# Node stages between the layers of a four-layer graph network, written out: wide activations, an in-place normalise, weights loaded in two parts

## The chip, the cores and the metric

One core of one Trainium2 chip. The metric is the device time of one launch in microseconds (us). TensorE is PE in the profile (PEld its weight loads), VectorE is DVE, ScalarE is ACT, GpSimd is POOL, SyncE is SP. A difference of less than about 0.2% can't be told from no change here.

## The reference

2048 nodes of 512 features, 32768 edges sorted by destination. Four layers, each followed by a residual and a layer norm over the features:

```python
x = _layernorm(x + L0(x, W, src, dst, edge_weight))        # x @ W.T, weighted gather, segment sum
x = _layernorm(x + L1(x, edge_attr_64, ...))   # relu(x[src] + e @ W_e + b) summed; (x + sum) @ W1, batch norm, silu, @ W2, batch norm, silu
x = _layernorm(x + L2(x, edge_attr_4, edge_attr_8, ...))   # x projected (W_up), gathered, multiplied per edge with an MLP's output, summed, projected (W_out)
x = _layernorm(x + L3(x, src, dst, deg, W_self, W_neigh, bias, gamma, beta))  # x @ W_self.T + mean of neighbours @ W_neigh.T + bias, layer norm, gamma, beta
```

All data are float32.

## The kernel before, in words

The kernel is written by hand: each engine has its own instruction queue, worked off in order, and queues wait for each other through counting semaphores (`wait_ge(sem, value)` holds up everything behind it in that queue). A node tile is 128 nodes; there are NT = 16. The nodes' state `x_res` stays in SBUF as 16 tiles of 128x512. `acc` (128x16384) is the accumulator of the edge sums, `hT` holds layer 1's hidden activations with features on the partitions, `gath[0..7]` are eight buffers of 128x512, `bank[0..7]` the eight PSUM banks, `wbuf` holds weights. Each edge layer runs 18 turns of 16 gathers: GpSimd gathers 128 rows of a node table in DRAM by an indirect DMA into one of the `gath` buffers, and issues the next when the buffer eight back is free; TensorE sums them by one-hot matmuls and VectorE adds the result into `acc`. The gathers of a layer can start only when the table is stored whole.

The helper `turns` emits a first and a last turn as straight code and a register loop (`Fori`) between; `ahead` shifts an index within such a loop.

**Stage A** is the node stage between layers 1 and 2. The second batch norm of layer 1 gives `bscale` and `bshift`. Then:

- ScalarE `act1` (line 826): for each node tile four Silus of 128x128 from `hT` into `gath[2+s]`, s the tile's parity.
- TensorE `back1` (1217): four 128x128 transposes of that into `bank[s]`.
- VectorE `back1` (1670): adds it to `x_res`, and `bn_stats`. After the loop, `bn_aggr` for all 16, one Sqrt on ScalarE (839), one reciprocal.
- VectorE `norm1` (1687): normalises each tile twice with the same numbers, once into `gath[4+s]` (1692, `L1_xn`), once into `x_res` (1695, `x_norm`).
- TensorE `uturn` (1228): four transposes into `bank[2+s]`; ScalarE `keep1` (841) copies them out; TensorE `up1` (1245): four matmuls with `wup` into `bank[4+s]`; ScalarE `up1` (852) copies them, scaled, into `gath[s]`; SyncE `up` (409) stores that to the table of layer 2.

After this the MLP of the last two half turns (`turn_ef`, `layer`, `hidden`) runs, and layer 2's edges.

**Stage B** is the node stage between layers 2 and 3. ScalarE `copy2` (911) copies a node's 128x1024 sums from `acc` into `dn[s]`; TensorE `turn2n` (1302) transposes them in eight pieces; ScalarE `turned2n` (920) copies them out to `dnT[s]`; TensorE `nodes2` (1318) does eight matmuls with `wo`; VectorE `sum2` (1752) adds `x_res`, takes the moments, ScalarE `root` gives the root, and VectorE `norm` (1559) writes the normalised tile to `x_res`. GpSimd clears `seen` when the first copy is done and the first half of `acc` when all 16 are (548 to 551). SyncE `nodes3` (437) stores each tile to layer 3's table, and when the last matmul is done loads all of layer 3's weights. VectorE (1780) waits for all of those before it makes the first one-hot of layer 3:

```python
            sp.wait_ge(sem("L2_mm"), NT)
            load(w3, a["w3"].rearrange("(k p) n -> p k n", p=P), "s_dense")
            for k, name in enumerate(("bias", "gamma", "beta")):
                load((bias3, gamma3, beta3)[k], a[name], "s_dense")
```

In layer 3's turns 1 to 16 one node tile each is also multiplied with the self weights (`own3`), between the edges' matmuls. The neighbour weights and gamma are used after the edges.

Of the kernel before, what the change touches and what calls it, by code (L numbers as in the profile page):

```python
# [24 lines left out]
P = 128  # L25
# [75 lines left out]
def build(nc, a):  # L101
    ctx = ExitStack()
    with ctx:
# [182 lines left out]
        w3 = wbuf[:, 0:4096].rearrange("p (k n) -> p k n", k=8)  # L286
        bias3, gamma3, beta3 = (wbuf[:, 4096 + D * k:4096 + D * (k + 1)] for k in range(3))
# [19 lines left out]
        def _(sp):  # L307
# [101 lines left out]
            def up(i):  # L409
                for s in range(2):  # L410
                    n = i * 2 + s
                    sp.wait_ge(sem("L1_ub"), n + 1)
                    gate(sp)
                    sp.dma_start(table[1][bass.ds(n * P, P), :], gath[s][:, :]).then_inc(sem(f"L1_st{s}"), 16)

            turns(sp, NT // 2, up)


# [18 lines left out]
            def nodes3(i):  # L437
                for s in range(2):
                    n = i * 2 + s
                    sp.wait_ge(sem("x_norm"), 2 * NT + n + 1)  # L440
                    gate(sp)
                    sp.dma_start(table[2][bass.ds(n * P, P), :], x_res[:, bass.ds(n, 1), :]).then_inc(sem("L2_st"), 16)

            turns(sp, NT // 2, nodes3)
# [13 lines left out]
        def _(pool):  # L458
# [93 lines left out]
            gather(3, table[2], "L2_st", 16 * NT, "seg")  # L552

            for n in range(NT):
# [6 lines left out]
        def _(act):  # L561
# [264 lines left out]
            def act1(i):  # L826
                for s in range(2):
                    n = i * 2 + s

                    wait(act, sem("L1_btr"), n - 1)  # L830
                    for g in range(4):
                        ins = nc.scalar.activation(gath[2 + s][:, P * g:P * g + P], hT[:, g, bass.ds(n * P, P)], ACT.Silu,
                                                   bias=bshift[:, g:g + 1], scale=bscale[:, g:g + 1])
                    ins.then_inc(sem("L1_sT"), 1)

            turns(act, NT // 2, act1)

            act.wait_ge(sem("L1_mv"), 1)
            nc.scalar.activation(nstd[:, :], nmv[:, :, 1], ACT.Sqrt, bias=eps_ln[:, :]).then_inc(sem("L1_std"), 1)

            def keep1(i, ss):
                at_n = ahead(i, ss, 2, NT // 2)
                if at_n is None:
                    return
                _, s, n = at_n
                act.wait_ge(sem("L1_utr"), n + 1)
# [5 lines left out]
            def up1(i):
                for s in range(2):
                    n = i * 2 + s
                    keep1(i, s + 1)
                    act.wait_ge(sem("L1_umm"), n + 1)

                    wait(act, sem(f"L1_st{s}"), i * 16)
                    nc.scalar.activation(gath[s][:, :], bank[4 + s][:, :], ACT.Copy, scale=P ** -0.5).then_inc(sem("L1_ub"), 1)

            turns(act, NT // 2, up1)
# [49 lines left out]
            def copy2(i, ss):  # L911
                at_n = ahead(i, ss, 2, NT // 2)
                if at_n is None:
                    return
                _, s, n = at_n
                act.wait_ge(sem("L2_acc"), NG)
                wait(act, sem("L2_ntr"), n - 1)
                nc.scalar.activation(dn[s][:, :, :], acc2[:, bass.ds(n, 1), :], ACT.Copy).then_inc(sem("L2_hs"), 1)

            def turned2n(i, ss):  # L920
                at_n = ahead(i, ss, 2, NT // 2)
                if at_n is None:
                    return
                _, s, n = at_n
# [5 lines left out]
            copy2(0, 0)  # L930
            copy2(0, 1)
            turned2n(0, 0)
            copy2(0, 2)
            turned2n(0, 1)

            def nodes2(i):
                for s in range(2):
                    n = i * 2 + s
                    copy2(i, s + 3)
                    turned2n(i, s + 2)  # L940
                    root(2, n, s)

            turns(act, NT // 2, nodes2, last=2)
# [72 lines left out]
        def _(pe):  # L1016
# [200 lines left out]
            def back1(i):  # L1217
                for s in range(2):
                    n = i * 2 + s
                    pe.wait_ge(sem("L1_sT"), n + 1)  # L1220
                    wait(pe, sem("L1_z"), n - 1)
                    for g in range(4):
                        ins = nc.tensor.transpose(bank[s][:, P * g:P * g + P], gath[2 + s][:, P * g:P * g + P], ident[:, :])
                    ins.then_inc(sem("L1_btr"), 1)

            turns(pe, NT // 2, back1)

            def uturn(i, ss):
                at_n = ahead(i, ss, 2, NT // 2)
                if at_n is None:  # L1230
                    return
                _, s, n = at_n
                pe.wait_ge(sem("L1_xn"), n + 1)
                wait(pe, sem("L1_uT"), n - 1)
                nc.tensor.transpose(bank[2 + s][:, 0:P], gath[4 + s][:, 0:P], ident[:, :])
                for m in range(3):
                    ins = nc.tensor.transpose(bank[2 + s][:, P * m + P:P * m + 2 * P],
                                              gath[4 + s][:, P:D].rearrange("p (u m) -> p m u", m=3)[:, m, :], ident[:, :])
                ins.then_inc(sem("L1_utr"), 1)

            pe.wait_ge(sem("s_wup"), 32)
            pe.wait_ge(sem("L1_ev2"), 16)
            uturn(0, 0)

            def up1(i):
                for s in range(2):
                    n = i * 2 + s
                    uturn(i, s + 1)
                    pe.wait_ge(sem("L1_uT"), n + 1)
                    wait(pe, sem("L1_ub"), n - 1)  # L1250
                    for m in range(4):
                        ins = nc.tensor.matmul(bank[4 + s][:, P * m:P * m + P], gath[6 + s][:, P * m:P * m + P],
# [618 lines left out]
```

## Time and profile before

| | us |
|---|---|
| median of 3 runs | 2715.5 (2712.83 to 2715.62) |
| profiled execution | 2714.32 |
| its span in the profile | 2712.4 |
| PE busy | 2373.4 (87%) |
| DVE busy | 2041.9 (75%) |
| POOL busy | 1645.9 (61%) |
| ACT busy | 1299.8 (48%) |

The span is what the profile covers from the first to the last instruction; all times of instructions below count from its start. The shares of busy time are averages over stages that have different limits.

### The profile page before, as it was taken

What the parts mean: (1) busy time and instruction counts of PE and PEld (TensorE: products, weight loads), DVE (VectorE), ACT (ScalarE), POOL (GpSimd) and SP (SyncE); (2) the same over time, 40 slices, a digit from 0 to 9 for tenths busy, and PEclk for the clock granted to TensorE, in tenths of its full rate; (3) what the DMA queues carried; (4) which work ended last, traced back from release to release, by engine and by line L of the source; (5) the groups of instructions that cost most, each with busy time, mean ns of one, the idle gap of its engine ahead of it and who ended that gap; (6) DMA issues with size and microseconds to landing.
All of it is one profiled execution on the core that took longest, in us unless ns stands there. A gap on an engine that the chain in (4) does not pass through costs nothing.

```text
span 2712.4 us, 49621 instructions
## 1 busy us (share of the span) xinstructions
PE 2373.4 (87%) x9340; PEld 1414.7 (52%) x9340; DVE 2041.9 (75%) x5269; ACT 1299.8 (48%) x3440; POOL 1645.9 (61%) x1731
## 2 busy tenths in 40 slices
PE   1977729999939999989997899999999977999987
PEld 0466614444426666644444677777777773333333
DVE  7599928878779999962105599999999965666648
ACT  1488823333246666551325677777777650101005
POOL 4777777777757666630002577777777616777742
PEclk9999959999969999999997899999999998999999
DMA  9422248888857777760000544544445326777751
GB/s 315 117 61 60 66 151 283 287 288 289 270 168 221 217 217 218 216 116 0 0 0 29 163 146 146 153 142 145 147 147 151 113 77 214 203 204 204 204 113 63
DMA packets 222538, 428.77 MB, mean 158 GB/s; under 512 B 100368, under 2 KB 102032, under 8 KB 222352
## 3 DMA queue, kind: packets, MB, share of 16 engines
q0 software_dynamic: 99072, 308.37, 39.0%
q1 hardware_dynamic: 117184, 109.56, 12.9%
q10 hardware_dynamic: 6224, 10.20, 1.1%
q8 instruction: 21, 0.34, 0.1%
q14 instruction: 37, 0.30, 0.0%
HBM read 363.65 MB, written 62.13 MB: 157 GB/s over the span
## 4 chain that ended last, share of the span: by engine, by line
PE 39%; DVE 20%; issue 11%; DMA 7%; DVEq 4%; ACT 2%; POOL 2%; SPq 0%; POOLq 0%; ACTq 0%
PE bank L1112 8%; PE bank L1118 6%; DMA gath<-nodes,idx 5%; PE bank L1211 4%; PE bank L1198 4%; PE bank L1179 3%; DVE dot L1718 3%; DVE acc L1746 3%; DVE dot L1713 3%; PE bank L1089 2%; DVE msg L1612 2%; DVE prod L1723 2%; PE bank L1292 1%; PE bank L1153 1%; PE bank L1354 1%
## 5 line engine op out<-in xcount | busy, mean ns | idle before, releaser
L495 POOL DMA_INDIRECT gath<-nodes,idx x576 | 563.4, 978 | 232.2 <-issue 133.0
L535 POOL DMA_INDIRECT gath<-nodes,idx x288 | 294.4, 1022 | 214.2 <-PE bank L1296 83.0
L891 ACT ACTIVATE scaled<-wbuf,slot 128x128 f32<-128x128 f32 x1152 | 364.2, 387 | 0.4 <-POOL wbuf L524 0.4
L482 POOL DMA_INDIRECT slots_by_dst<-stage_d,drow x256 | 274.3, 1072 | 115.0 <-issue 74.4
L1118 PE MATMUL bank<-gath,wbuf 128*128 128x512 f32 x576 | 295.6, 619 | 51.5 <-DVE wbuf L1511 27.0
L495 POOL DMA_INDIRECT gath<-projected,idx x272 | 261.4, 961 | 85.6 <-issue 61.2
L1294 PEld LDWEIGHTS bank<-prod,scaled 128*128 128x128 f32 x1728 | 238.4, 192 | 138.8 <-issue 138.8
L1292 PE MATMUL bank<-prod,scaled 128*128 128x512 f32 x576 | 294.6, 593 | 0.0
L1112 PE MATMUL bank<-gath,small 128*128 128x512 f32 x544 | 263.4, 602 | 10.6 <-DVE small L1508 4.4
L1528 DVE TENSOR_TENSOR acc<-acc,bank 128x512 f32 x272 | 186.8, 687 | 94.4 <-PE bank L1112 80.8
L1294 PE MATMUL bank<-prod,scaled 128*128 128x128 f32 x1728 | 239.7, 275 | 0.0
L1179 PE MATMUL bank<-msg,oh 128*128 128x512 f32 x432 | 220.5, 592 | 0.5 <-ACT msg L738 0.5
L1069 PE MATMUL bank<-of_tile,of_lane 128*128 128x272 f32 x1024 | 169.3, 307 | 56.0 <-ACT of_lane L637 55.5
L1118 PEld LDWEIGHTS bank<-gath,wbuf 128*128 128x128 f32 x576 | 96.4, 190 | 220.3 <-issue 191.5
L738 ACT ACTIVATE msg<-msg 128x512 f32<-128x512 f32 x216 | 136.4, 631 | 149.3 <-DVE msg L1612 149.3
L887 ACT ACTIVATE dot<-gath,slot 128x128 f32<-128x128 f32 x288 | 115.1, 400 | 187.0 <-DVE prod L1723 186.5
L1153 PE MATMUL bank<-we_hi,rowT 128*128 128x512 f32 x288 | 195.8, 680 | 9.7 <-DVE msg L1612 8.1
L1612 DVE TENSOR_TENSOR msg<-bank,gath 128x512 f32<-128x512 f32 x288 | 196.1, 681 | 10.5 <-PE bank L1154 7.0
L524 POOL TENSOR_SCALAR wbuf<-iota,slot 128x128 f32<-128x128 f32 x288 | 181.2, 629 | 9.4 <-PE bank L1296 0.2
L1746 DVE TENSOR_TENSOR acc<-acc,bank 128x512 f32 x288 | 183.1, 674 | 3.2 <-PE bank L1296 2.8
L1069 PEld LDWEIGHTS bank<-of_tile,of_lane 128*128 128x128 f32 x1024 | 140.5, 188 | 85.5 <-DVE of_lane L1465 56.5
L1112 PEld LDWEIGHTS bank<-gath,small 128*128 128x128 f32 x544 | 96.2, 191 | 129.9 <-issue 97.1
(244 smaller groups left out, 4902.9 us busy)
## 6 DMA issues: line engine op xcount, KB each, us to landing
acc<-slots_by_dst SPq DMA_DIRECT2D x70, 320.0 KB, 4.7
last_parts<-hidden SPq DMA_DIRECT2D x36, 512.0 KB, 3.9
gath<-nodes,idx POOLq DMA_INDIRECT x864, 3.6
slots_by_dst<-pad_d SPq DMA_DIRECT2D x1, 11520.0 KB, 35.2
hidden<-last_hi SPq DMA_DIRECT2D x72, 128.0 KB
hidden<-last_lo SPq DMA_DIRECT2D x72, 128.0 KB
stage_d<-in_edge_attr SPq DMA_DIRECT2D x32, 256.0 KB
nodes<-gath SPq DMA_DIRECT2D x32, 256.0 KB, 2.0
```

Of the source, the lines that this page charges most:

```text
L482: pool.indirect_dma_start(slots_d, bass.IndirectOffsetOnAxis(ap=drow[:, h, k:k + 1], axis=0), stage_d[:, h, k, :], None).then_inc(sem(f"s_ ...
L495: pool.indirect_dma_start(gath[k][:, :], None, source, bass.IndirectOffsetOnAxis(ap=idx[:, h, k:k + 1], axis=0))\
L535: pool.indirect_dma_start(gath[k][:, :], None, table[1], bass.IndirectOffsetOnAxis(ap=idx[:, h, k:k + 1], axis=0))\
L891: nc.scalar.activation(scaled[j % 4][:, m, :], oh2[:, k, :], ACT.Copy, scale=y[:, m:m + 1])\
L1069: ins = nc.tensor.matmul(bank[value][:, 0:ST0], of_lane[j % 4][:, value, :], of_tile[j % 4][:, :], start=isinstance(i, int) and i == 0 and ...
L1112: nc.tensor.matmul(bank[j % 4][:, :], oh[:, k, :], gath[k][:, :], start=True, stop=True)\
L1118: nc.tensor.matmul(bank[j // 2 % 4][:, :], oh[:, k, :], gath[k][:, :], start=j % 2 == 0, stop=j % 2 == 1)\
L1179: nc.tensor.matmul(bank[4 + j // 2 % 2][:, :], oh1[:, j % H8, :], msg[j % 4][:, :], start=j % 2 == 0, stop=j % 2 == 1).then_inc(sem("L1_se ...
L1292: nc.tensor.matmul(bank[b][:, :], o[:, 0, :], q[:, 1:5, :], start=first, stop=last)
L1294: nc.tensor.matmul(bank[2 + b][:, P * m:P * m + P], o[:, 1 + m, :], q[:, 0, :], start=first and m == 0, stop=False, skip_group_check=True)
L1612: v.tensor_tensor(msg[j % 4][:, :], bank[j % 4][:, :], gath[k][:, :], ALU.add).then_inc(sem("L1_add"), 1)
L1746: ins = v.tensor_tensor(at, at, bank[2 * part + b][:, :], ALU.add)
```

## The change

In stage A, ScalarE applies the Silu in place to `hT`, 128x512 at a time, 16 in all (one for four node tiles and 128 features). TensorE transposes from `hT`. The two loops of TensorE become one, with `uturn` five tiles and `up1` six tiles behind `back1`; VectorE takes aggregate, reciprocal (for four tiles at a time) and normalise into the same loop, and ScalarE takes its root for four tiles at a time. VectorE normalises each tile once, in place, and TensorE reads `x_res` instead of the copy in `gath`. In stage B, `copy2` goes, and TensorE transposes from `acc`; GpSimd clears `seen` when layer 2's sums are complete and the half of `acc` when 8 tiles are transposed. Of layer 3's loads, the self weights, bias and beta (1.5 MB) are issued by SyncE in layer 2, before its second turn, into parts of `wbuf` that are free by then; the neighbour weights and gamma (1.25 MB) in layer 3, once 64 gathered tiles are summed. All loops of these stages but VectorE's of stage B (`sum2`, `nodes2`) are straight code.

```diff
@@ addresses
-        w3 = wbuf[:, 0:4096].rearrange("p (k n) -> p k n", k=8)
-        bias3, gamma3, beta3 = (wbuf[:, 4096 + D * k:4096 + D * (k + 1)] for k in range(3))
+        w_self = wbuf[:, 2048:4096].rearrange("p (k n) -> p k n", k=4)
+        w_neigh = wbuf[:, 0:2048].rearrange("p (k n) -> p k n", k=4)
+        bias3, gamma3, beta3 = wbuf[:, 5120:5632], wbuf[:, 4096:4608], wbuf[:, 6656:7168]
@@ sync
-            turns(sp, NT // 2, up)
+            for n in range(NT):
+                sp.wait_ge(sem("L1_ub"), n + 1)
+                sp.dma_start(table[1][n * P:n * P + P, :], gath[n % 2][:, :]).then_inc(sem(f"L1_st{n % 2}"), 16)
...
             sp.wait_ge(sem("mlp_st"), 64 * HALVES)
+            load(w_self, a["w3"].rearrange("(k p) n -> p k n", p=P)[:, 0:4, :], "s_dense")
+            load(bias3, a["bias"], "s_dense")
+            load(beta3, a["beta"], "s_dense")
             with sp.Fori(1, TURNS - 1) as i:
                 stack2(i)
...
-            sp.wait_ge(sem("L2_mm"), NT)
-            load(w3, a["w3"].rearrange("(k p) n -> p k n", p=P), "s_dense")
-            for k, name in enumerate(("bias", "gamma", "beta")):
-                load((bias3, gamma3, beta3)[k], a[name], "s_dense")
+            sp.wait_ge(sem("L3_seg"), 4 * U)
+            load(w_neigh, a["w3"].rearrange("(k p) n -> p k n", p=P)[:, 4:8, :], "s_dense")
+            load(gamma3, a["gamma"], "s_dense")
@@ gpsimd
-            pool.wait_ge(sem("L2_hs"), 1)
+            pool.wait_ge(sem("L2_acc"), NG)
             pool.memset(seen[:, :, :].bitcast(F32), 0.0).then_inc(sem("s_az"), 1)
-            pool.wait_ge(sem("L2_hs"), NT)
+            pool.wait_ge(sem("L2_ntr"), NT // 2)
             pool.memset(acc[:, 0:NT * D], 0.0).then_inc(sem("s_az"), 1)
@@ scalar, stage A (act1, keep1, up1 and their loops removed)
+            def silu2(piece):
+                c, g = divmod(piece, 4)
+                at = hT[:, g, c * 512:c * 512 + 512]
+                nc.scalar.activation(at, at, ACT.Silu, bias=bshift[:, g:g + 1], scale=bscale[:, g:g + 1]).then_inc(sem("L1_sT"), 1)
+
+            def root1(c):
+                act.wait_ge(sem("L1_mv"), 4 * c + 4)
+                nc.scalar.activation(nstd[:, 4 * c:4 * c + 4], nmv[:, 4 * c:4 * c + 4, 1], ACT.Sqrt, bias=eps_ln[:, :])\
+                    .then_inc(sem("L1_std"), 1)
+
+            def keep1(n):
+                act.wait_ge(sem("L1_utr"), n + 1)
+                wait(act, sem("L1_umm"), n - 1)
+                nc.scalar.activation(gath[6 + n % 2][:, :], bank[2 + n % 2][:, :], ACT.Copy).then_inc(sem("L1_uT"), 1)
+
+            def up1(n):
+                act.wait_ge(sem("L1_umm"), n + 1)
+                wait(act, sem(f"L1_st{n % 2}"), n // 2 * 16)
+                nc.scalar.activation(gath[n % 2][:, :], bank[4 + n % 2][:, :], ACT.Copy, scale=P ** -0.5).then_inc(sem("L1_ub"), 1)
+
+            for piece in range(16):
+                silu2(piece)
+            for n in range(4, NT + 6):
+                if n % 4 == 0 and n <= NT:
+                    root1(n // 4 - 1)
+                if 5 <= n < NT + 5:
+                    keep1(n - 5)
+                if n >= 6:
+                    up1(n - 6)
@@ tensor, stage A
+            def back1(n):
+                pe.wait_ge(sem("L1_sT"), 4 * (n // 4) + 4)
+                wait(pe, sem("L1_z"), n - 1)
+                for g in range(4):
+                    ins = nc.tensor.transpose(bank[n % 2][:, P * g:P * g + P], hT[:, g, n * P:n * P + P], ident[:, :])
+                ins.then_inc(sem("L1_btr"), 1)
+
+            def uturn(n):
+                s = n % 2
+                pe.wait_ge(sem("x_norm"), NT + n + 1)
+                wait(pe, sem("L1_uT"), n - 1)
+                nc.tensor.transpose(bank[2 + s][:, 0:P], x_res[:, n, 0:P], ident[:, :])
...
+            for n in range(NT + 6):
+                if n < NT:
+                    back1(n)
+                if 5 <= n < NT + 5:
+                    uturn(n - 5)
+                if n >= 6:
+                    up1(n - 6)
@@ tensor, stage B: turn2n(n) waits for L2_acc once, and not for L2_hs
+                    at = n * 2 * D + P * k
+                    ins = nc.tensor.transpose(bank[2 * s + k // 4][:, P * (k % 4):P * (k % 4) + P], acc[:, at:at + P], ident[:, :])
@@ vector, stage A
+            def inverse1(c):
+                dve.wait_ge(sem("L1_std"), c + 1)
+                v.reciprocal(nstd[:, 4 * c:4 * c + 4], nstd[:, 4 * c:4 * c + 4]).then_inc(sem("L1_rs"), 4)
+
+            def normed1(n):
+                dve.wait_ge(sem("L1_rs"), n // 4 * 4 + 4)
+                v.tensor_scalar(x_res[:, n, :], x_res[:, n, :], nmv[:, n, 0:1], nstd[:, n:n + 1], ALU.subtract, ALU.mult)\
+                    .then_inc(sem("x_norm"), 1)
+
             for n in range(NT):
+                dve.wait_ge(sem("L1_btr"), n + 1)
+                v.tensor_tensor(x_res[:, n, :], x_res[:, n, :], bank[n % 2][:, :], ALU.add).then_inc(sem("L1_z"), 1)
+                dve.wait_ge(sem("L1_z"), n + 1)
+                step(v.bn_stats(nst[:, n, :], x_res[:, n, :]))
+                v.bn_aggr(nmv[:, n, :], nst[:, n, :]).then_inc(sem("L1_mv"), 1)
+                if n % 4 == 0 and n > 0:
+                    inverse1(n // 4 - 1)
+                if n >= 5:
+                    normed1(n - 5)
+            inverse1(NT // 4 - 1)
+            for n in range(NT - 5, NT):
+                normed1(n)
@@ vector, layer 3
-            dve.wait_ge(sem("s_dense"), 16 * 7)
+            dve.wait_ge(sem("s_dense"), 16 * 6)
```

## Rows read from the trace of the kernel before

**Rows 1.** The page's chain that ended last, its shares by engine.
```profile
PE 39%; DVE 20%; issue 11%; DMA 7%; DVEq 4%; ACT 2%; POOL 2%; SPq 0%; POOLq 0%; ACTq 0%
```

**Rows 2.** ScalarE in order of time, stage A: start, us, what, [idle before <-releaser].
```profile
1448.31 24.73 ACT L832 ACTIVATE gath<-hT,bshift,bscale 128x128 f32<-128x128 f32 x64
1473.06 1.28 ACT L839 ACT_TABLE_LOAD   x1
...
1488.82 0.60 ACT L859 ACTIVATE gath<-bank 128x512 f32<-128x512 f32 x1 [0.45 <-DMA nodes<-gath]
...
1504.93 0.60 ACT L859 ACTIVATE gath<-bank 128x512 f32<-128x512 f32 x1 [0.93 <-DMA nodes<-gath]
```

**Rows 3.** VectorE in order of time, stage B.
```profile
2174.53 1.28 DVE L1746 TENSOR_TENSOR acc<-acc,bank 128x512 f32 x2 [2.18 <-PE bank L1296]
...
2217.61 5.60 DVE L1562 TENSOR_SCALAR x_res<-wbuf,mv,rstd 128x512 f32 x1
...
2249.63 0.48 DVE L1511 TENSOR_SCALAR wbuf<-iota,slot 128x128 f32<-128x128 f32 x2 [17.72 <-DMA wbuf<-in_beta]
```

**Rows 4.** ScalarE in order of time, layer 1's wide Silus.
```profile
1330.69 11.38 ACT L808 ACTIVATE acc<-acc,bshift,bscale 128x512 f32<-128x512 f32 x16
```

**Rows 5.** TensorE in order of time, stage A.
```profile
1450.02 1.12 PE L1223 MATMUL bank<-ident,gath 128*128 128x128 f32 x4 [5.46 <-ACT gath L832]
...
1478.22 0.44 PE L1235 MATMUL bank<-ident,gath 128*128 128x128 f32 x1 [4.01 <-DVE gath L1692]
...
1479.17 0.48 PE L1235 MATMUL bank<-ident,gath 128*128 128x128 f32 x1
...
1480.08 1.99 PE L1252 MATMUL bank<-wup,gath 128*128 128x128 f32 x8
...
1481.86 0.42 PE L1235 MATMUL bank<-ident,gath 128*128 128x128 f32 x1
...
1484.71 1.06 PE L1252 MATMUL bank<-wup,gath 128*128 128x128 f32 x8
...
1485.61 0.27 PE L1235 MATMUL bank<-ident,gath 128*128 128x128 f32 x1
```

**Rows 6.** VectorE in order of time, stage A.
```profile
1451.17 0.69 DVE L1675 TENSOR_TENSOR x_res<-x_res,bank 128x512 f32<-128x512 f32 x1 [3.37 <-PE bank L1223]
1451.89 0.69 DVE L1677 BATCH_NORM_STATS2 nst<-x_res 128x6 f32<-128x512 f32 x1
...
1477.53 0.55 DVE L1692 TENSOR_SCALAR gath<-x_res,nmv,nstd 128x512 f32<-128x512 f32 x1
```

**Rows 7.** VectorE in order of time, layer 3's written-out node stage.
```profile
2643.51 0.69 DVE L1803 BATCH_NORM_STATS2 st<-gath 128x6 f32<-128x512 f32 x1
...
2644.33 0.66 DVE L1819 TENSOR_TENSOR gath<-gath,x_res 128x512 f32<-128x512 f32 x1
```

**Rows 8.** Windows: us; busy us of five engines (instructions); granted clock, DMA share, GB/s.
```profile
1450.00:1462.00 12.00, 8.92 (x32) 5.74 (x32) 9.43 (x14) 12.00 (x32) 9.05 (x1) 0.50 0.17 48
1484.20:1487.00 2.80, 2.80 (x27) 2.80 (x27) 1.72 (x4) 2.17 (x4) 0.00 (x0) 1.00 0.31 115
1515.00:1525.00 10.00, 5.65 (x12) 2.21 (x10) 1.55 (x3) 4.04 (x10) 5.86 (x8) 0.50 0.58 166
```

**Rows 9.** TensorE in order of time, stage B.
```profile
2177.05 3.56 PE L1311 MATMUL bank<-ident,dn 128*128 128x128 f32 x16 [2.82 <-ACT dn L918]
```

**Rows 10.** GpSimd in order of time, stage B.
```profile
2216.01 6.92 POOL L551 MEMSET acc<- 128x8192 f32 x1 [35.53 <-ACT dn L918]
...
2234.57 1.02 POOL L495 DMA_INDIRECT gath<-nodes,idx  x1 [11.63 <-DMA nodes<-x_res]
...
2243.39 0.95 POOL L495 DMA_INDIRECT gath<-nodes,idx  x1 [0.30 <-issue]
...
2257.53 0.94 POOL L495 DMA_INDIRECT gath<-nodes,idx  x1 [0.30 <-PE bank L1118]
```

**Rows 11.** The page's DMA issues: what, engine, count, us from issue to landing.
```profile
gath<-nodes,idx POOLq DMA_INDIRECT x864, 3.6
```

More of the change, by code:

```diff
@@ L434, in _ @@
             stack2(TURNS - 1)
[L437 to L444, printed above, removed]
-            sp.wait_ge(sem("L2_mm"), NT)
-            load(w3, a["w3"].rearrange("(k p) n -> p k n", p=P), "s_dense")
-            for k, name in enumerate(("bias", "gamma", "beta")):
-                load((bias3, gamma3, beta3)[k], a[name], "s_dense")
+            for n in range(NT):
+                sp.wait_ge(sem("x_norm"), 2 * NT + n + 1)
+                sp.dma_start(table[2][n * P:n * P + P, :], x_res[:, n, :]).then_inc(sem("L2_st"), 16)
+            sp.wait_ge(sem("L3_seg"), 4 * U)
+            load(w_neigh, a["w3"].rearrange("(k p) n -> p k n", p=P)[:, 4:8, :], "s_dense")
+            load(gamma3, a["gamma"], "s_dense")
             for n in range(NT):
@@ L824, in _ @@
             act.wait_ge(sem("L1_bn"), 2)
[L826 to L834, printed above, removed]
@@ L852, in up1 @@
[L852 to L861, printed above, removed]
+                nc.scalar.activation(gath[6 + n % 2][:, :], bank[2 + n % 2][:, :], ACT.Copy).then_inc(sem("L1_uT"), 1)
@@ L908, in _, with turned2n @@
             turns(act, TURNS, edges2)
[L911 to L924, printed above, removed]
+            def turned2n(n):
+                s = n % 2
                 act.wait_ge(sem("L2_ntr"), n + 1)
@@ L928, in turned2n @@
                     nc.scalar.activation(dnT[s][:, 4 * b:4 * b + 4, :], bank[2 * s + b][:, :], ACT.Copy).then_inc(sem("L2_nT"), 1)
[L930 to L943, printed above, removed]
+            turned2n(0)
+            turned2n(1)
+            for n in range(NT):
+                if n + 2 < NT:
+                    turned2n(n + 2)
+                root(2, n, n % 2)
             def idx3(i, hh):
@@ L1215, in _ @@
             turns(pe, 4, second1)
[L1217 to L1233, printed above, removed]
+            def back1(n):
[4 more added lines that the diff above has]
+                ins.then_inc(sem("L1_btr"), 1)
@@ L1239, in uturn, with up1 @@
                 ins.then_inc(sem("L1_utr"), 1)
+            def up1(n):
+                s = n % 2
+                pe.wait_ge(sem("L1_uT"), n + 1)
+                wait(pe, sem("L1_ub"), n - 1)
+                for m in range(4):
+                    ins = nc.tensor.matmul(bank[4 + s][:, P * m:P * m + P], gath[6 + s][:, P * m:P * m + P],
+                                           wup[:, min(m, 1), :], start=True, stop=True)
+                ins.then_inc(sem("L1_umm"), 1)
             pe.wait_ge(sem("s_wup"), 32)
@@ L1242, in _ @@
             pe.wait_ge(sem("L1_ev2"), 16)
[L1243 to L1252, printed above, removed]
-                                               wup[:, min(m, 1), :], start=True, stop=True)
-                    ins.then_inc(sem("L1_umm"), 1)
@@ L1380, in _ @@
                 for k in range(4, 8):
-                    ins = nc.tensor.matmul(bank[4 + s][:, :], dnT[s][:, k, :], w3[:, k, :], start=k == 4, stop=k == 7)
+                    ins = nc.tensor.matmul(bank[4 + s][:, :], dnT[s][:, k, :], w_neigh[:, k - 4, :], start=k == 4, stop=k == 7)
                 ins.then_inc(sem("L3_mm"), 1)
@@ L1668, in _ @@
             batch(2, hT, 4, "L1_ev2")
-            def back1(i):
-                for s in range(2):
-                    n = i * 2 + s
-                    at = x_res[:, bass.ds(n, 1), :]
-                    dve.wait_ge(sem("L1_btr"), n + 1)
-                    v.tensor_tensor(at, at, bank[s][:, :], ALU.add).then_inc(sem("L1_z"), 1)
-                    dve.wait_ge(sem("L1_z"), n + 1)
-                    v.bn_stats(nst[:, bass.ds(n, 1), :], x_res[:, bass.ds(n, 1), :]).then_inc(sem("L1_nst"), 1)
@@ L1679, in _ @@
-            turns(dve, NT // 2, back1)
-            dve.wait_ge(sem("L1_nst"), NT)
-            for n in range(NT):
-                ins = v.bn_aggr(nmv[:, n, :], nst[:, n, :])
-            ins.then_inc(sem("L1_mv"), 1)
-            dve.wait_ge(sem("L1_std"), 1)
-            step(v.reciprocal(nstd[:, :], nstd[:, :]))
-            def norm1(i):
-                for s in range(2):
-                    n = i * 2 + s
-                    wait(dve, sem("L1_utr"), n - 1)
-                    v.tensor_scalar(gath[4 + s][:, :], x_res[:, bass.ds(n, 1), :], nmv[:, bass.ds(n, 1), 0:1],
-                                    nstd[:, bass.ds(n, 1)], ALU.subtract, ALU.mult).then_inc(sem("L1_xn"), 1)
-                    dve.wait_ge(sem("L1_xn"), n + 1)
-                    v.tensor_scalar(x_res[:, bass.ds(n, 1), :], x_res[:, bass.ds(n, 1), :], nmv[:, bass.ds(n, 1), 0:1],
-                                    nstd[:, bass.ds(n, 1)], ALU.subtract, ALU.mult).then_inc(sem("x_norm"), 1)
```

64 lines of the change are left out of this document (21 added, 43 removed).

## Prediction

> **What bounds the kernel now.** I read the page's chain first [rows 1]: the whole run is spread over the edge loops, and no engine is the bound everywhere, so the change can only be judged in the two node stages that it rewrites. I then read the order in time of each engine there. Stage A, between layers 1 and 2, runs from the first narrow Silu at 1448.3 to the end of the last table eviction at 1504.93 + 0.60 = 1505.5 [rows 2]; behind it stand the MLP tail and then the gathers of layer 2, which wait for the whole table, so each us of stage A is a us of the run. It has two halves. In the first, ScalarE sets the pace: 64 narrow Silus in 24.7 us, 1.55 per node tile. In the second, a tile leaves every (1504.93 - 1488.82) / 11 = 1.46 us, and what ends ScalarE's wait is the store of the tile two before. Stage B, between layers 2 and 3, runs from VectorE's last accumulate at 2174.5 + 1.28 = 2175.8 to the first edge work of layer 3. VectorE waits 17.7 us there for the load of all layer-3 weights [rows 3], while eight gathers already lie in their buffers.
>
> **Stage A, wide activations.** Sixteen Silus of 128x512 take the place of 64 of 128x128. The same form in layer 1 took 11.4 us for 16 [rows 4], 0.71 each, so ScalarE ends at 1448.3 + 11.4 = 1459.7, not 1473.0. The first tile comes later, after four wide pieces (2.9 us): PE starts at 1451.3, VectorE at 1451.3 + 1.12 [rows 5] = 1452.4. In the first five tiles VectorE does add, statistics and aggregate: 0.72 from add to statistics [rows 6], 0.82 from statistics over the aggregate to the next instruction [rows 7], 1.54 in all. Tile 4 is through at about 1460.2. The first root needs ScalarE's table load (1.28, rows of line 839 in [rows 2]) and about 0.3: the reciprocal is done at 1461.5.
>
> **Stage A, the loop that is merged.** This is the step that decides. Before, returning activations to node rows (`back1`) and the projection for layer 2 (`uturn`, `up1`) were two loops. Now index n of TensorE's queue is: `back1(n)`, `uturn(n-5)`, `up1(n-6)`. `uturn(n-5)` waits for `x_norm` of tile n-5. VectorE's queue at index n is: add(n), which waits for `back1(n)`, statistics, aggregate, and only then `normed1(n-5)`, which gives that `x_norm`. Both queues are in order. So TensorE can't reach `back1(n+1)` before VectorE has finished its index n, and VectorE can't begin n+1 before TensorE has done `uturn(n-5)`, `up1(n-6)` and `back1(n+1)`. The distance of five tiles hides the root, but nothing of this: the two engines take turns from n = 5 to 15. What is queued behind the waiting `uturn` is exactly what VectorE needs next.
>
> One turn costs, at the clock of this stretch: VectorE 0.72 + 0.82 + 0.55 [rows 6, 7] = 2.09; to TensorE 0.14 (1477.53 + 0.55 to 1478.22); `uturn` 0.95 (1478.22 to 1479.17), `up1` 1.78 (1480.08 to 1481.86), `back1` 1.12 [rows 5], 0.03 back. Sum 6.13 us, of which TensorE works 3.85, 63%. The first `x_norm` is due at 1461.5 + 2.1 = 1463.6. Index 6 has no `up1` yet: 4.3, to 1467.9. Indexes 7 to 15 are nine turns of 6.13 = 55.2, and two reciprocals with their wait 0.5: 1523.6. Then the last root: ScalarE does it only after it has moved `up1(9)` out: 0.14 + 0.95 + 1.99 + 0.60 + 0.3, reciprocal 0.2, normalise 0.55, about 4.7: 1528.3. Now VectorE gives tiles 12 to 15 at once, and TensorE has six `up1` and five `uturn` left. The same start took 1489.4 - 1478.2 = 11.2 us for five tiles before [rows 2, 5] (slow clock, then paced by the stores); the sixth `up1` adds 1.8, less some that the pace of 1.46 takes up: 12.5. End 1528.3 + 0.1 + 12.5 = 1540.9 where it was 1505.5: **35.4 us later**. The 13 us by which ScalarE is done earlier, and the copy into gath that VectorE drops (16 x 0.55), lie inside the turns and buy nothing more.
>
> **Which clock.** That price holds if TensorE keeps its lower clock. In 1450 to 1462 it was 8.92 of 12 us busy, 74%, at a granted 0.50, which is 1.2 GHz; in 1515 to 1525 it was 57% busy at 0.50; it stood at 1.00 (2.4 GHz) from 1484.2 on, only after both its rows had been full from 1478.2 with hardly a gap [rows 5, 8]. The new turns, 63% busy after a stretch at 0.50, lie between the two that stayed slow. The Trainium skill (TensorE: Matmul & The Clock Gate, Loop structure matters more than you think) says that a VectorE copy between the matmuls of one tile and the next doesn't break TensorE's warmth; by that rule the turns run at the full clock, and the sum, an estimate by this page, is that of R1 below, against 2740 by the rows. The trace agrees only where TensorE had first been full.
>
> **Stage B.** (1) ScalarE no longer copies each 128x1024 node tile; TensorE transposes out of acc. PE starts when the last accumulate is done, 2175.9, not 2177.05: 1.1 us. If the shorter idle also keeps its clock, up to 2.8, since 16 transposes took 3.56 [rows 9] where the full clock takes half. I take 1.1: such an idle ended at the lower clock. VectorE's own loop (`sum2`, `norm`) is unchanged and had to wait for itself, not for ScalarE, so the copies taken away buy nothing further. (2) The 6.92 us memset of acc holds up one VectorE normalise: 5.60 instead of 0.55 [rows 3, 10], a stall of 5.05. Its wait changes from all 16 copies to half of the transposes, so it falls on tile 4 or 5 instead of 12, and stalls a normalise there; the time is on VectorE's path either way. Bounds -5.05 (no normalise in it) to +1.9 (the whole 6.92). I take 0. (3) The load. VectorE's wait of 17.7 goes, but the next thing is late at once: the gathers start at 2234.6 because they wait for the whole table, and one lands in about 3.6 [rows 10, 11]. What decides is when POOL, which issues one each 1.26 ((2243.39 - 2234.57) / 7), can go on. Gather 11 was issued at 2257.53; with no stop it goes at 2243.39 + 4 x 1.26 = 2248.4. Gain **9.1 us** of the 17.7, since eight were fetched ahead. From there POOL stops only 0.3 between two issues, on its own account: it paces layer 3, so this shift reaches the end. (4) The loads that are moved: self weights, bias and beta (1.5 MB) go onto SP's queue before the second turn of layer 2, with four hidden stores ahead and the next `stack2` half a turn later; neighbour weights and gamma (1.25 MB) in turn 4 of layer 3, where SP has nothing else. 2.75 MB took at most 17.7 us, so 9.7 and 8.0; eight buffers less the landing give 8 x 1.26 - 3.6 = 6.5 us of slack. If a load shut out every gather it would cost 3.2 and 1.5. So 0 to 4.7; I take 0, as the gathers use only part of the engines. (5) Straight code in place of register loops on SP, ScalarE and TensorE: 0; the waits of these engines lie on others. No row prices it alone; a whole handover takes 0.14, so 16 tiles bound it to some 2 us either way.
>
> **Sum.** Profiled execution 2714.3 (span 2712.4 and 1.9 around it; the median of the runs is 2715.5, 1.2 higher) + 35.4 - 1.1 - 9.1 = 2739.5; I say **2740**. Own range of this case 2731 to 2747: 3 us on eleven turns, the moved memset, the clock's 1.7, the loads' 4.7.
>
> **Rivals.** *R1, the turns run at the full clock.* For it: TensorE stays at 1.00 in sparse stretches after full ones, and 3.85 us of work without a gap in each turn. Against: [rows 8]. `up1` is then 0.90 (1484.71 to 1485.61), the others half of 0.95 and 1.12: turn 2.09 + 0.17 + 0.48 + 0.90 + 0.56 = 4.2. From 1463.6: 3.3 + 9 x 4.2 + 0.5 = 1505.2, root 3.4, tail 9.8: 1518.4, +12.9, and 2714.3 + 12.9 - 10.2 = 2717. A mix of clocks lies between, at 2720 to 2730. Chance 0.10. *R2, the queues don't lock* and VectorE alone paces the merged loop: 11 x 2.09 from 1461.5 gives 1484.5, and the stores' pace ends the stage near 1495.5, 10 us earlier; total 2714.3 - 10 - 10.2 = 2694, faster. It holds only if `back1(n+1)` stands ahead of `uturn(n-5)`, which the diff's order contradicts; the point from which it decides is a turn under 3.3 us. Chance 0.04. *R3, the load collides:* the transfer in layer 2 or 3 shuts out the gathers and takes 5 us or more on top of the forecast: 2745 to 2752. Against: slack and unused engines. Chance 0.06. The forecast keeps 0.80.
>
> **Numbers.** The range 2728 to 2748 holds nine tenths of the forecast's case, half of R3 and some of the mixed clocks: about 0.8. A measurement here tells 0.2%, 5.4 us, from no change. Slower by more: forecast, R3 and the mixed clocks, 0.89. Within: R1 at 2717, 0.06. Faster: R2 and a little, 0.05.
>
> **What would show it.** In stage A of the changed kernel: TensorE waits for `x_res` and VectorE for `bank`, both about 11 times, some 2.1 and 4 us each; granted clock 0.50 from 1450 to about 1530; `x_norm` every 6.1 us; last eviction near 1541. In stage B: no wait for in_beta, PE's first edge matmul 3 to 4 us after the first gather, a 5 to 6 us normalise near tile 5. I am wrong if the clock rises in the turns, or if TensorE's wait for x_res is short.

## The result and the profile after

The changed kernel takes 2727.9 us in the median of six runs (2721.7 to 2730.8) where the kernel before took 2715.6 beside it (2712.8 to 2717.2): ratio 1.0045, interval 1.0031 to 1.0058, 12 us slower. The forecast was 2740 in a range of 2728 to 2748: the direction came, the size was half of the 25 forecast, and the median lies just under the range.

The profiled execution of the changed kernel has a span of 2727.3, before 2712.4. Cut at the same events (first Silu of stage A, end of its last table eviction, first `dot` of layer 2's edges, VectorE's last accumulate, layer 3's first gather), the two spans differ so:

| stretch, us | before | after | difference | forecast |
|---|---|---|---|---|
| to the first Silu of stage A | 1448.3 | 1453.3 | +4.9 | 0 |
| stage A | 57.2 | 83.0 | +25.8 | +35.4 |
| MLP tail | 17.8 | 15.7 | -2.1 | 0 |
| layer 2's edges | 652.5 | 651.4 | -1.2 | 0 |
| stage B | 58.8 | 56.7 | -2.1 | -1.1 |
| layer 3 from its first gather | 477.8 | 467.4 | -10.4 | -9.1 |

The first line isn't the change's: code up to there is the same in all kernels of this study, and ten profiles put the first Silu anywhere from 1446.4 to 1453.8, the kernel before itself at 1448.3 and 1447.4, the changed kernel at 1453.3 and order (below), which differs from it only behind that point, at 1447.1. So a difference of a few us between two single profiles says nothing by itself; stages are compared by their own lengths. The last line needs the same care: in the three profiles that keep the old loads this stretch is 475.4 to 480.9 long (mean 478.0), in the seven with the moved loads 467.4 to 474.7 (mean 470.8). The moved loads are worth some 7.3 there, and the 10.4 of this pair is in part chance.

TensorE in order of time in stage A of the changed kernel (start, us, what, and in brackets how long it idled before and what ended that):

```profile
1472.66 0.48 PE L1194 MATMUL bank<-ident,x_res 128*128 128x128 f32 x1 [2.16 <-DVE x_res L1631]
1472.93 0.85 PE L1196 MATMUL bank<-ident,x_res 128*128 128x128 f32 x3
1473.57 1.92 PE L1205 MATMUL bank<-wup,gath 128*128 128x128 f32 x8
1475.27 1.06 PE L1187 MATMUL bank<-ident,hT 128*128 128x128 f32 x4
1478.49 0.48 PE L1194 MATMUL bank<-ident,x_res 128*128 128x128 f32 x1 [2.16 <-DVE x_res L1631]
...
1484.37 0.33 PE L1194 MATMUL bank<-ident,x_res 128*128 128x128 f32 x1 [2.23 <-DVE x_res L1631]
1484.54 0.51 PE L1196 MATMUL bank<-ident,x_res 128*128 128x128 f32 x3
1484.89 1.46 PE L1205 MATMUL bank<-wup,gath 128*128 128x128 f32 x8
1486.13 1.06 PE L1187 MATMUL bank<-ident,hT 128*128 128x128 f32 x4
1489.35 0.47 PE L1194 MATMUL bank<-ident,x_res 128*128 128x128 f32 x1 [2.16 <-DVE x_res L1631]
...
1527.24 0.33 PE L1194 MATMUL bank<-ident,x_res 128*128 128x128 f32 x1 [1.58 <-DVE x_res L1631]
```

VectorE in order of time, the same stage:

```profile
1476.37 0.69 DVE L1636 TENSOR_TENSOR x_res<-x_res,bank 128x512 f32<-128x512 f32 x1 [3.77 <-PE bank L1187]
1477.10 0.69 DVE L1638 BATCH_NORM_STATS2 nst<-x_res 128x6 f32<-128x512 f32 x1
1477.82 0.18 DVE L1639 BATCH_NORM_AGGREGATE nmv<-nst 128x2 f32<-128x6 f32 x1
1477.92 0.52 DVE L1631 TENSOR_SCALAR x_res<-x_res,nmv,nstd 128x512 f32<-128x512 f32 x1
```

These answer to [rows 5, 6]. Read the two brackets against each other: TensorE idles 2.16 for VectorE's `x_res`, VectorE idles 3.77 for TensorE's `bank`. In the whole stage TensorE has ten such waits of 2.15 to 2.59, and VectorE one of 2.06 and nine of 2.92 to 3.77. Neither is the bound; each stands while the other works. The turn is 5.83 in the first pair of rows and 4.98 in the second, where the first row of `uturn` and part of `up1` are short: 0.33 and 1.46 instead of 0.48 and 1.92. The granted clock says why, turn by turn (windows; columns as in [rows 8]):

```profile
1472.60:1478.50 5.90, 3.69 (x17) 3.29 (x17) 2.00 (x5) 1.19 (x2) 0.00 (x0) 0.50 0.13 47
...
1484.40:1489.40 5.00, 2.84 (x17) 2.44 (x17) 2.00 (x4) 1.19 (x2) 0.00 (x0) 0.60 0.14 54
...
1517.00:1522.80 5.80, 3.67 (x16) 3.27 (x16) 1.99 (x4) 1.19 (x2) 0.00 (x0) 0.50 0.12 45
...
1527.20:1532.00 4.80, 4.76 (x42) 4.76 (x43) 1.81 (x4) 3.19 (x6) 0.00 (x0) 1.00 0.37 137
```

The clock didn't stay at 0.50: cut turn by turn like this, six of the nine turns have a mean above it (0.57 to 0.74). In one of the six TensorE's rows are nearly as long as at 0.50, so that its full clock fell into idle time; the other five turns were shorter. From 1527.2 on, with TensorE busy without a gap, it stood at 1.00.

Stage B, VectorE and then GpSimd of the changed kernel, the rows that answer to [rows 3, 10], and TensorE's that answers to [rows 9]:

```profile
2222.16 0.69 DVE L1502 BATCH_NORM_STATS2 stats<-wbuf 128x6 f32<-128x512 f32 x1
...
2223.43 5.66 DVE L1517 TENSOR_SCALAR x_res<-wbuf,mv,rstd 128x512 f32 x1
...
2257.51 1.45 DVE L1466 TENSOR_SCALAR wbuf<-iota,slot 128x128 f32<-128x128 f32 x6
```

```profile
2221.88 6.93 POOL L543 MEMSET acc<- 128x8192 f32 x1 [15.04 <-PE bank L1268]
2259.91 1.02 POOL L487 DMA_INDIRECT gath<-nodes,idx  x1 [31.10 <-DMA nodes<-x_res]
...
2273.80 0.95 POOL L487 DMA_INDIRECT gath<-nodes,idx  x1 [0.30 <-PE bank L1084]
```

```profile
2203.32 1.97 PE L1268 MATMUL bank<-ident,acc 128*128 128x128 f32 x16 [1.64 <-DVE acc L1694]
```

The 17.7 us wait for the weights is gone: VectorE makes its first one-hots of layer 3 at 2257.51 with no wait in front of them, and the twelfth gather is issued 2273.80 - 2259.91 = 13.9 after the first, before 2257.53 - 2234.57 = 23.0 [rows 10]. The stall by the memset came along with it, 5.66 instead of 5.60. The first transposes of stage B now run at full clock, 1.97 instead of 3.56.

### The profile page after: what moved, and what is told of

Its sections match the earlier page's. It is cut to its first block, busy times and chain, and to the rows that moved or that the text cites. A ratio compares the mean times of both kernels' runs of the same rounds, so it can differ in the third digit from the quotient of the medians.

```text
span 2727.3 us, 49058 instructions
## 1 busy us (share of the span) xinstructions
PE 2378.6 (87%) x9340; PEld 1426.3 (52%) x9340; DVE 2033.2 (75%) x5256; ACT 1274.4 (47%) x3379; POOL 1642.4 (60%) x1731
## 4 chain that ended last, share of the span: by engine, by line
PE 40%; DVE 19%; issue 10%; DMA 8%; DVEq 3%; POOL 2%; ACT 2%; SPq 0%; POOLq 0%; ACTq 0%
PE bank L1078 7%; PE bank L1084 6%; DMA gath<-nodes,idx 6%; PE bank L1177 4%; PE bank L1164 4%; PE bank L1145 3%; DVE dot L1666 3%; DVE acc L1694 3%; DVE dot L1661 2%; PE bank L1055 2%; PE bank L1253 2%; DVE msg L1567 2%; DVE prod L1671 2%; PE bank L1255 1%; PE bank L1119 1%
## 5 line engine op out<-in xcount | busy, mean ns | idle before, releaser
L487 POOL DMA_INDIRECT gath<-nodes,idx x576 | 558.6, 970 | 245.6 <-issue 130.9
L487 POOL DMA_INDIRECT gath<-projected,idx x272 | 261.0, 960 | 87.1 <-issue 56.5
L1492 DVE TENSOR_TENSOR seen<-seen,wbuf 128x256 f32 x144 | 61.5, 427 | 141.5 <-PE bank L1084 137.9
## 6 DMA issues: line engine op xcount, KB each, us to landing
slots_by_dst<-pad_d SPq DMA_DIRECT2D x1, 11520.0 KB, 35.4
```

The costliest lines, as they stand in the source:

```text
L487: pool.indirect_dma_start(gath[k][:, :], None, source, bass.IndirectOffsetOnAxis(ap=idx[:, h, k:k + 1], axis=0))\
```

## The experiments

Eight kernels in two groups. In the first the kernel before took 2717.6 (17 runs), in the second 2713.7 (13 runs). Ratios are to those.

**a_only**: the kernel before with the diff's parts for stage A alone (wide Silus, merged loop, straight code), stage B and the loads as before. As the core of its edit, TensorE's loop:

```diff
-            turns(pe, NT // 2, back1)
...
+            for n in range(NT + 6):
+                if n < NT:
+                    back1(n)
+                if 5 <= n < NT + 5:
+                    uturn(n - 5)
+                if n >= 6:
+                    up1(n - 6)
```

> The kernel before with stage A of the change alone. Theory of the locked queues: stage A (first Silu to last table eviction) takes about 83 us where it took 57, the MLP tail behind it 2 us less, nothing else moves: 2715.5 + 24 = 2739, and the start of stage A lies where it lay before, within what two executions differ. Rival, that straight code costs time outside the turns: stage A also starts some 5 us later than before, and the total is 2744 or more.

Measured: 2735.5, ratio 1.0061 (1.0048 to 1.0074), 18 us slower. Stage A is 85.1 long in its profile, against 57.2; in the changed kernel the same code took 83.0, so one profile gives this stage to some 2 us.

**b_only**: the rest of the diff alone (stage B and the loads), stage A as before. As its core, the condition for clearing `acc`, TensorE's source in stage B, which is `acc` and no longer ScalarE's copy `dn`, and one of the waits on the loads:

```diff
-            pool.wait_ge(sem("L2_hs"), NT)
+            pool.wait_ge(sem("L2_ntr"), NT // 2)
...
-                    ins = nc.tensor.transpose(bank[2 * s + k // 4][:, P * (k % 4):P * (k % 4) + P], dn[s][:, k, :], ident[:, :])
+                    at = n * 2 * D + P * k
+                    ins = nc.tensor.transpose(bank[2 * s + k // 4][:, P * (k % 4):P * (k % 4) + P], acc[:, at:at + P], ident[:, :])
...
-            dve.wait_ge(sem("s_dense"), 16 * 7)
+            dve.wait_ge(sem("s_dense"), 16 * 6)
```

> The kernel before with stage B and the split loads alone. Theory: 2 us at the start of the stage and 9 to 10.5 us from the load that is no longer waited for: 2703 to 2705. Rival, that the load is only moved into a collision with the gathers of layer 2 or 3: 2708 or more, with a longer layer 2 or 3.

Measured: 2705.8, ratio 0.9953 (0.9939 to 0.9966), 12 us faster; stage A 56.9, stage B 56.7, layer 3 474.1. So the change is a loss and a gain laid on top of each other, and the loss is wholly in stage A. The parts add up to 17.8 - 11.8 = 6 where the whole gave 12; each of the three has an interval of about 3.5 us to either side, so they only just agree. The profiles of the two parts don't settle it, as each is of the slowest run of its kernel: a_only's of 2743.3 (the others 2733.5 to 2736.1), with 23.6 more in its stages than before; b_only's of 2713.9 (the others 2700.2 to 2710.3), with only 4 less. So the size of each part rests on the medians, its place on the stages' lengths, and the difference of 6 stays open.

**order**: the changed kernel with one index moved. `uturn` and `up1` come one tile later, so that TensorE has `back1(n)` behind it before it needs the tile that VectorE normalises in index n-1. No work is added or removed.

```diff
-            for n in range(NT + 6):
+            for n in range(NT + 7):
                 if n < NT:
                     back1(n)
-                if 5 <= n < NT + 5:
-                    uturn(n - 5)
-                if n >= 6:
-                    up1(n - 6)
+                if 6 <= n < NT + 6:
+                    uturn(n - 6)
+                if n >= 7:
+                    up1(n - 7)
```

(and the same in ScalarE's loop, with `keep1`).

> The changed kernel with TensorE's and ScalarE's projection one index later, so that back1(n+1) no longer stands behind the wait for normed1(n-5); work and code size are the same. Theory of the locked queues: the turns of 5.6 us fall to what VectorE needs, 2.1 to 2.4 us; stage A takes some 49 us; total 2728 - 34 = 2694, faster than both kernels. Rival, that TensorE's lower clock is the cause: 3.7 us a tile at the lower clock, stage A 65 us or more, total 2708 or above.

Measured: 2690.0, ratio 0.9897 (0.9882 to 0.9911). Stage A is 48.7, 34 less than in the changed kernel. Its TensorE and VectorE in order of time:

```profile
1471.34 0.33 PE L1194 MATMUL bank<-ident,x_res 128*128 128x128 f32 x1
...
1472.75 0.60 PE L1187 MATMUL bank<-ident,hT 128*128 128x128 f32 x4
1473.53 0.33 PE L1194 MATMUL bank<-ident,x_res 128*128 128x128 f32 x1 [0.18 <-DVE x_res L1631]
```

```profile
1471.40 0.69 DVE L1636 TENSOR_TENSOR x_res<-x_res,bank 128x512 f32<-128x512 f32 x1
...
1473.38 0.69 DVE L1636 TENSOR_TENSOR x_res<-x_res,bank 128x512 f32<-128x512 f32 x1
```

The brackets of 2.16 and 3.77 are gone. VectorE goes from tile to tile without a wait, a tile takes it 2.0 to 2.2 us (here 1471.40 to 1473.38), and TensorE works in its shadow. This settles the lock: nothing else was changed. It also raised the clock, so it doesn't yet say how much of the loss was the clock's:

```profile
1466.00:1496.00 30.00, 26.10 (x215) 23.89 (x214) 18.80 (x42) 18.08 (x37) 0.00 (x0) 1.00 0.34 127
```

**filler**: the changed kernel, its order kept, with two matmuls of no use behind each `back1` from index 5 on, so that TensorE doesn't idle while it waits. Nothing is left out, work is added.

```diff
                     back1(n)
+                if 5 <= n <= NT:
+                    for _ in range(2):
+                        nc.tensor.matmul(bank[6][:, :], ident[:, :], hT[:, 0, 0:512], start=True, stop=True)
                 if 5 <= n < NT + 5:
```

> The changed kernel with two useless 128x512 matmuls into a free bank ahead of each wait for x_norm (n = 5 to 16), 1.7 us at the full clock; they fit into the 2.1 us in which TensorE stands still. The queues stay locked. Theory, that the lock costs two engines' times in a row and the clock only scales TensorE's: granted clock near 1.00 in the turns, a turn of 4.2 to 4.4 us, stage A about 71 us, total 2716. Rival, that the clock follows something else or the fillers delay the wait: 2728 or more.

Measured: 2714.9, ratio 0.9991 (0.9981 to 1.0001); stage A 69.6. Its windows, TensorE and one wait of VectorE:

```profile
1466.00:1500.00 34.00, 30.42 (x161) 19.78 (x161) 16.24 (x34) 9.64 (x19) 0.00 (x0) 0.97 0.15 55
```

```profile
1477.05 0.33 PE L1194 MATMUL bank<-ident,x_res 128*128 128x128 f32 x1 [0.52 <-DVE x_res L1634]
...
1478.88 1.88 PE L1216 MATMUL bank<-hT,ident 128*128 128x512 f32 x4
1481.20 0.33 PE L1194 MATMUL bank<-ident,x_res 128*128 128x128 f32 x1 [0.44 <-DVE x_res L1634]
```

```profile
1479.08 0.69 DVE L1639 TENSOR_TENSOR x_res<-x_res,bank 128x512 f32<-128x512 f32 x1 [2.09 <-PE bank L1187]
```

With the gap filled the granted clock is 0.97, and a turn takes 4.15 (1477.05 to 1481.20), which is the 4.2 that R1 gave it. VectorE still waits about 2.1 in every turn. So 83.0 - 69.6 = 13.4 us of the loss are the clock's, and the lock itself costs the other 21 (69.6 against 48.7) even at full clock. Whether the clock rose because the gap was filled, or because it was filled with this sort of matmul, filler alone doesn't tell; but order has no matmuls added and stood at 1.00 too, once the gaps were gone. Here the Trainium skill (TensorE: Matmul & The Clock Gate, Loop structure matters more than you think) says that a copy by VectorE between two tiles' matmuls leaves TensorE warm. In filler, where the matmuls follow at once, the trace agrees with 0.97; in the changed kernel, where they don't, it had a mean of 0.50 to 0.74 per turn.

**load_only**: the kernel before with the loads of layer 3's weights split and moved, the register loops, the copies and stage A kept.

```diff
+            load(w_self, a["w3"].rearrange("(k p) n -> p k n", p=P)[:, 0:4, :], "s_dense")
+            load(bias3, a["bias"], "s_dense")
+            load(beta3, a["beta"], "s_dense")
             with sp.Fori(1, TURNS - 1) as i:
...
-            sp.wait_ge(sem("L2_mm"), NT)
-            load(w3, a["w3"].rearrange("(k p) n -> p k n", p=P), "s_dense")
...
+            sp.wait_ge(sem("L3_seg"), 4 * U)
+            load(w_neigh, a["w3"].rearrange("(k p) n -> p k n", p=P)[:, 4:8, :], "s_dense")
+            load(gamma3, a["gamma"], "s_dense")
```

> The kernel before with only the loads of layer 3 split and moved. Theory: no wait for in_beta, the 32nd gather of layer 3 some 9 us after its first earlier than before (39 us in place of 48), 1 to 2 us given back where the neighbour weights land in turns 4 and 5: total 8 to 10 us less than before. Rival, that the load was hidden anyway or collides: less than 4 us.

Measured: 2708.3, ratio 0.9978 (0.9966 to 0.9990), 6 us faster and not the 8 to 10 expected. GpSimd, in order of time, of this kernel at the 76th to 78th gather of layer 3:

```profile
2327.79 0.95 POOL L497 DMA_INDIRECT gath<-nodes,idx  x1 [0.30 <-issue]
2331.28 0.94 POOL L497 DMA_INDIRECT gath<-nodes,idx  x1 [2.55 <-PE bank L1121]
2333.88 0.95 POOL L497 DMA_INDIRECT gath<-nodes,idx  x1 [1.65 <-PE bank L1121]
```

Counted from the first gather, the 33rd was issued at 2272.90 - 2232.48 = 40.4 where it was 2283.87 - 2234.57 = 49.3 before: 8.9 gained. At the 97th it is 125.2 against 130.9: 5.7 are left, about what the runs show. Between them stand these two stops, 2.25 + 1.35 longer than the usual 0.30. TensorE and a window of this kernel, just ahead of them:

```profile
2325.00 1.77 PE L1121 MATMUL bank<-gath,wbuf 128*128 128x512 f32 x2 [3.62 <-DMA gath<-nodes,idx]
```

```profile
2324.00:2328.00 4.00, 1.77 (x2) 0.30 (x2) 0.85 (x2) 0.00 (x0) 3.04 (x4) 0.66 1.05 406
```

The queues move 406 GB/s here where they move about 205 in the kernel before: SyncE's second load (1.25 MB) runs beside the gathers, TensorE waits 3.62 for one that lands late, and GpSimd then waits for the buffers. The changed kernel has a smaller stop at the same place, 1.35 once, and kept 8.3 at the 97th gather (122.6). No run moved the load elsewhere.

**wide_two_loops**: b_only with 16 wide Silus in place in stage A, but the two loops of before.

```diff
-            turns(act, NT // 2, act1)
+            for piece in range(16):
+                c, g = divmod(piece, 4)
+                at = hT[:, g, c * 512:c * 512 + 512]
+                nc.scalar.activation(at, at, ACT.Silu, bias=bshift[:, g:g + 1], scale=bscale[:, g:g + 1]).then_inc(sem("L1_sT"), 1)
```

> The kernel with stage B alone changed, plus the wide Silus, with the two loops of TensorE and VectorE as before. Theory: ScalarE is done 13 us earlier, but VectorE needs 1.54 us a tile where ScalarE gave one each 1.55, and the first tile comes 1.3 us later: stage A 57 to 59 us, total within 3 us of the kernel with stage B alone (ratio to before 0.9953). Rival, that ScalarE's narrow Silus bound the stage: stage A 50 us or less, total 6 us or more below it.

Measured: 2703.7, ratio 0.9961 (0.9947 to 0.9974), no different from b_only; stage A 56.5 against 56.9. ScalarE is done early and then stands:

```profile
1448.54 11.39 ACT L827 ACTIVATE hT<-hT,bshift,bscale 128x512 f32<-128x512 f32 x16
1459.95 1.28 ACT L830 ACT_TABLE_LOAD   x1
1476.34 0.31 ACT L830 ACTIVATE nstd<-nmv,eps_ln 128x16 f32<-128x16 f32 x1 [15.11 <-DVE nmv L1643]
```

The root comes 27.8 after the first Silu; before it came at 1476.9 - 1448.3 = 28.6. VectorE's add and statistics need 1.42 per tile, back to back; two of its rows, in order of time:

```profile
1463.87 0.67 DVE L1636 TENSOR_TENSOR x_res<-x_res,bank 128x512 f32 x1
...
1465.29 0.67 DVE L1636 TENSOR_TENSOR x_res<-x_res,bank 128x512 f32 x1
```

The narrow Silus had 1.55 per tile, so a faster ScalarE found VectorE as the next bound at once.

**best**: order, and the memset of `acc` taken from GpSimd; ScalarE clears a tile's part of it behind the root of each of the first eight tiles.

```diff
-            pool.wait_ge(sem("L2_ntr"), NT // 2)
-            pool.memset(acc[:, 0:NT * D], 0.0).then_inc(sem("s_az"), 1)
...
                 root(2, n, n % 2)
+                if n < NT // 2:
+                    at = acc[:, n * 2 * D:(n + 1) * 2 * D]
+                    ins = nc.scalar.activation(at, at, ACT.Copy, scale=0.0)
+                    if n == NT // 2 - 1:
+                        ins.then_inc(sem("s_az"), 1)
```

> The reordered kernel, with the first half of acc cleared by ScalarE in eight pieces of 128x1024 in stage B in place of GpSimd's one memset. Theory: no VectorE normalise of 5.6 us, stage B 5 us shorter (51 us), total 2690 - 5 = 2685. Rival, that ScalarE's extra 1 us a tile becomes the bound or the stall is off the path: 2690 or more.

Measured: 2686.9, ratio 0.9898 (0.9883 to 0.9913). Stage B is 51.2 long, 5.1 shorter than in order, and the long normalise is gone; ScalarE and VectorE:

```profile
2195.81 1.04 ACT L910 ACTIVATE acc<-acc 128x1024 f32<-128x1024 f32 x1
```

```profile
2195.81 0.55 DVE L1520 TENSOR_SCALAR x_res<-wbuf,mv,rstd 128x512 f32 x1
```

The whole isn't told from order: the ratio is the same, 0.9898 and 0.9897, each to its own group's kernel before. The profiled execution was the slowest of the four (2692.5, the others 2685.6 to 2687.1) and gave 3.5 us back in the MLP tail, 17.8 against 14.3, where it had the lower clock (0.50) and order's had 1.00. So the 5.1 are shown for stage B, and not for the kernel.

**before_again**: the kernel before once more.

> The kernel before, unchanged, for a second profile. If the 5 us by which stage A began later in the changed kernel are the spread of the gathers ahead of it, its start lies elsewhere than 1448.3 by 1 us or more here too; if they came from the change, it lies at 1448 to 1449.

Measured: 2716.4. First Silu at 1447.4, 0.9 earlier, which meets neither of the two cases written down; order's 1447.1 beside the changed kernel's 1453.3 is what shows the spread. Stage A 57.2, stage B 58.7, layer 3 481.0 against 477.8: the stages between repeat to 0.1 us, layer 3's long edge stretch only to a few us.

## Why the prediction came out half right

**The lock** was right in place, cause and count: TensorE's waits 2.16 and VectorE's up to 3.77, forecast 2.1 and 4; the first `x_norm` 15.2 us after the first Silu, forecast 15.3. R2's own figure, 2694, came once the order was changed (2690), and not before.

**The turn was mis-sized**: without the two reciprocals nine turns took 5.52 on average instead of 6.13 (whose terms add up to 6.11), which makes 5.5 us. Half of that is arithmetic: at the lower clock throughout a turn took 5.83 = 2.07 (VectorE) + 0.05 (handover) + 0.91 + 1.71 + 1.06 (TensorE) + 0.03. Each of the forecast's rows came out a little long (0.14, 0.95, 1.78, 1.12); probably because they were read in a loop with another neighbour behind each, which no run shows. Nine times 0.3 is 2.7.

**The clock is the other half, and the step that failed**: "That price holds if TensorE keeps its lower clock", taken as 0.50 from 1450 to 1530. It was a mix. Five turns took 4.98 to 5.55, together 2.8 us less than at 0.50. The forecast had put the turns' 63% busy between two stretches that had stayed slow and took this as proof; [rows 8] only had stretches of a fixed sort of gap, and none in which work of 3.7 us and idle time of 2.2 take turns. It had the mix as a case, at 2720 to 2730, inside R1's tenth; that is where the result lies, and its chance was too small.

**The tail was mis-sized for the same reason.** From the last root TensorE works without a gap at a granted 1.00, and the stage ends 1536.2 - 1527.2 = 9.0 later. The forecast took 12.5 from the same start before, of which the first part had been at the lower clock. That is 3.5 us. With 0.3 on the last root and 0.3 on the start, the four differences make the 9.6 between 35.4 and 25.8; 2.8 + 3.5 = 6.3 of them are the clock's.

**The MLP tail** had no term. The full clock lasted into it: 15.7 instead of 17.8. Its windows in the changed kernel, which answer to the last row of [rows 8]:

```profile
1536.00:1542.00 6.00, 3.49 (x13) 1.70 (x13) 0.00 (x0) 3.54 (x8) 2.67 (x3) 1.00 0.87 296
1542.00:1552.00 10.00, 6.03 (x12) 2.62 (x12) 0.69 (x1) 3.42 (x8) 8.96 (x12) 0.57 0.68 207
```

**Wide activations buy nothing**: right. wide_two_loops adds that they would buy next to nothing without the lock too, since VectorE's 1.42 per tile stands right behind their 1.55.

**Stage B**, (1): 2.1 instead of 1.1, as the idle ahead of it was 1.64 and not 2.82 and the clock stayed up; the text's upper bound of 2.8 had that case. (2): right, the stall moved, 5.66 at 2223.43 instead of 5.60, and best shows that it is worth 5.1 within stage B. (3): forecast 9.1; at the twelfth gather it was 23.0 - 13.9 = 9.1, to the digit. (4) was set to 0 and isn't. The first load cost nothing that shows: layer 2's edges took 652.5 to 652.9 in the three profiles without it and 651.2 to 654.3 in the seven with it. The second had been allowed 1.5 at most. Against the kernel before, the seven profiles are ahead by 7.9 to 9.2 at the 73rd gather (mean 8.5) and by 4.8 to 8.3 at the 97th (mean 6.2), so it cost 2.3 on average, and 2.9 in load_only. The reason given, that "the gathers use only part of the engines", is what failed: beside the load the DMA share was 1.05 (window of load_only above), where it is about 0.7 in the kernel before. In layer 3's 10.4 of the changed kernel this is hidden, as its long edge stretch differs by a few us between executions anyway. (5): no run priced straight code by itself; load_only and b_only stand at 0.9978 and 0.9953, which is 6.8 us apart where stage B accounts for 1.9, but their intervals touch.

R1's price was right for its own condition (filler: 2715, R1: 2717). R3 didn't come.

**All terms together**, for the two profiled executions: 9.6 less than forecast in stage A, 2.1 in the MLP tail, 1.2 in layer 2, 1.0 in stage B and 1.3 in layer 3, against 4.9 more ahead of stage A, which isn't the change's. This makes 10.3 of the 10.4 between 2739.5 and 2729.1, and the median lies another 1.2 lower. The late start made the forecast look better than it was: by the stages alone it was 15 too high.

## What to carry to other kernels

When two loops are merged, write down both queues for one index and ask of each wait whether the instruction that ends it stands, on the other queue, behind something that this queue issues later: if so, the engines take turns, however many tiles the pipeline is deep (argued from the queues; run here only with five), and one more tile of distance on one side frees them (34 us of stage A here). Don't take a clock for a new rhythm of work from stretches of another one: price it at both levels and give the mix in between its own chance. A wait that is removed is worth only what the next late thing leaves of it (9 of 17.7 here), and a load that is moved has to be priced where it lands.

## What the runs showed of the hardware

- With about 3.7 us of TensorE work and 2.2 us of idle time in turns, the granted clock was neither level for long: 0.50 to 0.74 as a mean of single turns, turns of 4.98 to 5.83 us with the same instructions. Once the idle time was filled with matmuls of no use it was 0.97, and the kernel 13 us faster for it (15 by the ratios); once it was gone by the order of the loop, it was 1.00.
- The memset on GpSimd (2221.88 to 2228.81) let VectorE's statistics pass at their usual 0.69; only the normalise from SBUF to SBUF stood, from 2223.43 to 2229.09, 0.28 past the memset's end. The Trainium skill (SBUF — State Buffer, SBUF: two separate sides) says that VectorE and GpSimd share a port pair, which not every VectorE instruction takes, and which the engine that starts first locks for the whole of its instruction while the other waits; the trace agrees, with 5.66 for this one instruction and 0.69 for the statistics. While ScalarE cleared the same bytes (8 x 1.04 us), no VectorE row of stage B took longer than 0.70.
- A load of 1.25 MB beside the stream of gathers (406 GB/s for 4 us, where 205 are usual) made TensorE wait 3.62 us for a gather and stopped the issue of gathers for 3.6 us in load_only; the same load in the changed kernel stopped it for 1.05.
